# One-hots laid out entry by entry, list matmuls spread over the V pairs, gates and tile tables moved behind the one-hots

## The diff under test

The one-hot tiles change from [column, entry] to [entry, column] order. A matmul's two operands are then contiguous rows. So that VectorE still reads and writes neighbouring 16-bit pairs in its innermost dimension, each entry's place and token number is stored twice and broadcast over pairs of columns; the iota constants are no longer repeated per entry, and `const_h` shrinks from 840 KB to 84 KB. The mask is written in its own order instead of through a rearranged view. `list_block(0..3)` now follow V pairs 8, 9, 10 and 11. The four operations of the gates move from in front of the expert counts to behind the one-hots, and the list is finished before the tile tables instead of after them. The programs of SyncE, ScalarE and GpSimd are unchanged.

```diff
-        ohr = sb("onehot_r", [P, 2, P, KB], F16, zone)
-        oha = sb("onehot_a", [P, 2, NCOL, KB], F16, zone)
-        ohv = sb("onehot_v", [P, 2, NCOL, KB], F16, zone)
+        ohr = sb("onehot_r", [P, 2, KB, P], F16, zone)
+        oha = sb("onehot_a", [P, 2, KB, NCOL], F16, zone)
+        ohv = sb("onehot_v", [P, 2, KB, NCOL], F16, zone)
...
-        colA = sb("place_col", [P, 2 * NT], F16)
-        colR = sb("place_row", [P, 2 * NT], F16)
+        colA = sb("place_col", [P, 2 * NT, 2], F16)
+        colR = sb("place_row", [P, 2 * NT, 2], F16)
...
-                    ins = nc.tensor.matmul(ps_list, ohr[:, u % 2, :, k], ohv[:, u % 2, :, k],
+                    ins = nc.tensor.matmul(ps_list, ohr[:, u % 2, k], ohv[:, u % 2, k],
...
-                if i == 10:
-                    for u in range(NBLK):
-                        list_block(u)
+                if 0 <= i - 8 < NBLK:
+                    list_block(i - 8)
...
-            step(nc.vector.tensor_tensor(both_te, oh[:, :, 0, :], oh[:, :, 1, :], ALU.add))
+            step(nc.vector.tensor_tensor(both[:, :, :], oh[:, :, 0, :].rearrange("p t e -> p e t"),
+                                         oh[:, :, 1, :].rearrange("p t e -> p e t"), ALU.add))
...
             nc.vector.tensor_scalar(zst[:, 1:2], zst[:, 0:1], -SCALE, None, ALU.mult).then_inc(zneg_done, 1)
-            v.wait_ge(route_exp, 1)
-            step(nc.vector.tensor_reduce(c[2], prob[:, :, :], AX.X, ALU.add))
-            step(nc.vector.reciprocal(c[3], c[2]))
-            step(nc.vector.tensor_tensor(t8[:, :, :], both_te, prob[:, :, :], ALU.mult))
-            nc.vector.tensor_tensor(t8[:, :, :], t8[:, :, :], wide(c[3]), ALU.mult).then_inc(gates_done, 1)
...
-            step(nc.vector.tensor_copy(colA[:, :], pi))
-            step(nc.vector.scalar_tensor_tensor(colR[:, :], colA[:, :], -float(P), pf, ALU.mult, ALU.add))
+            twice = [P, 2 * NT, 2]
+            step(nc.vector.tensor_copy(colA[:, :, :], pi.unsqueeze(2).to_broadcast(twice)))
+            step(nc.vector.scalar_tensor_tensor(colR[:, :, :], colA[:, :, :], -float(P),
+                                                pf.unsqueeze(2).to_broadcast(twice), ALU.mult, ALU.add))
...
+            def pairs(rows):
+                return rows.rearrange("p k (c h) -> p k c h", h=2)
+            def iota(at, n):
+                return pairs(ch[:, at:at + n].unsqueeze(1).to_broadcast([P, KB, n]))
+            def per_row(col, n):
+                return col.unsqueeze(2).to_broadcast([P, KB, n // 2, 2])
...
-                nc.vector.tensor_tensor(ohr[:, u % 2], iota_r,
-                                        colR[:, k].unsqueeze(1).to_broadcast([P, P, KB]),
+                nc.vector.tensor_tensor(pairs(ohr[:, u % 2]), iota(C_IR, P), per_row(colR[:, k], P),
                                         ALU.is_equal).then_inc(rows_done, 1)
...
             for u in range(NBLK):
                 one_hots(u)
...
+            v.wait_ge(route_exp, 1)
+            step(nc.vector.tensor_reduce(c[2], prob[:, :, :], AX.X, ALU.add))
+            step(nc.vector.reciprocal(c[3], c[2]))
+            step(nc.vector.tensor_tensor(t8[:, :, :], both_te, prob[:, :, :], ALU.mult))
+            nc.vector.tensor_tensor(t8[:, :, :], t8[:, :, :], wide(c[3]), ALU.mult).then_inc(gates_done, 1)
+            v.wait_ge(listmm_done, NBLK)
+            pad = cf[:, C_PAD:C_PAD + NCOL]
+            step(nc.vector.scalar_tensor_tensor(idf[:, 0, :], ps_list, 0.0, pad, ALU.is_equal, ALU.mult))
+            step(nc.vector.scalar_tensor_tensor(idf[:, 1, :], ps_list, 0.0, idf[:, 0, :], ALU.is_le, ALU.add))
+            nc.vector.scalar_tensor_tensor(idt[:, :], ps_list, float(TOK // 2 - 1), idf[:, 1, :],
+                                           ALU.add, ALU.add).then_inc(list_done, 1)
...
             nc.vector.tensor_copy(tei[:, :], tef[:, :]).then_inc(tiles_done, 1)
 
-            v.wait_ge(listmm_done, NBLK)
-            pad = cf[:, C_PAD:C_PAD + NCOL]
...
-            nc.vector.scalar_tensor_tensor(idt[:, :], ps_list, float(TOK // 2 - 1), idf[:, 1, :],
-                                           ALU.add, ALU.add).then_inc(list_done, 1)
```

More of the change, by code:

```diff
@@ L52 @@
 C_B = 3 * P
-C_TOK, C_IA, C_IR = 0, 2 * NT, 2 * NT + NCOL * KB
-C_H = C_IR + P * KB
+C_TOK, C_IA, C_IR = 0, 4 * NT, 4 * NT + NCOL
+C_H = C_IR + P
 def build(nc, x, wlz, wvT, woT, b_o, w1T, w2T, const_f, const_b, const_h, zeros, out):
@@ L875, in _ @@
             v.wait_ge(xn_out, 16 * NJ)
-            iota_a = ch[:, C_IA:C_IA + NCOL * KB].rearrange("p (c k) -> p c k", k=KB)
-            iota_r = ch[:, C_IR:C_IR + P * KB].rearrange("p (r k) -> p r k", k=KB)
+            tok = ch[:, C_TOK:C_TOK + 4 * NT].rearrange("p (k h) -> p k h", h=2)
+            def pairs(rows):
[4 more added lines that the diff above has]
+                return col.unsqueeze(2).to_broadcast([P, KB, n // 2, 2])
             def one_hots(u):
@@ L883, in one_hots @@
                 k = slice(KB * u, KB * (u + 1))
-                nc.vector.tensor_tensor(oha[:, u % 2], iota_a,
-                                        colA[:, k].unsqueeze(1).to_broadcast([P, NCOL, KB]),
+                nc.vector.tensor_tensor(pairs(oha[:, u % 2]), iota(C_IA, NCOL), per_row(colA[:, k], NCOL),
                                         ALU.is_equal).then_inc(cols_done, 1)
-                nc.vector.tensor_tensor(ohr[:, u % 2], iota_r,
-                                        colR[:, k].unsqueeze(1).to_broadcast([P, P, KB]),
+                nc.vector.tensor_tensor(pairs(ohr[:, u % 2]), iota(C_IR, P), per_row(colR[:, k], P),
                                         ALU.is_equal).then_inc(rows_done, 1)
                 v.wait_ge(cols_done, u + 1)
-                nc.vector.tensor_tensor(ohv[:, u % 2], oha[:, u % 2],
-                                        ch[:, C_TOK + KB * u:C_TOK + KB * (u + 1)].unsqueeze(1).to_broadcast([P, NCOL, KB]),
+                nc.vector.tensor_tensor(pairs(ohv[:, u % 2]), pairs(oha[:, u % 2]), per_row(tok[:, k], NCOL),
                                         ALU.mult).then_inc(ohv_done, 1)
@@ L911, in _ @@
             nc.vector.tensor_copy(tei[:, :], tef[:, :]).then_inc(tiles_done, 1)
-            v.wait_ge(listmm_done, NBLK)
-            pad = cf[:, C_PAD:C_PAD + NCOL]
-            step(nc.vector.scalar_tensor_tensor(idf[:, 0, :], ps_list, 0.0, pad, ALU.is_equal, ALU.mult))
-            step(nc.vector.scalar_tensor_tensor(idf[:, 1, :], ps_list, 0.0, idf[:, 0, :], ALU.is_le, ALU.add))
-            nc.vector.scalar_tensor_tensor(idt[:, :], ps_list, float(TOK // 2 - 1), idf[:, 1, :],
-                                           ALU.add, ALU.add).then_inc(list_done, 1)
             def split_lo(n, place, q):
@@ L1002 @@
     ch = np.zeros((P, C_H), np.float16)
-    ch[:, C_TOK:C_TOK + 2 * NT] = np.repeat(tok + (tok >= 0), 2, axis=1)
-    ch[:, C_IA:C_IA + NCOL * KB] = np.repeat(np.arange(NCOL), KB)
-    ch[:, C_IR:C_IR + P * KB] = np.repeat(np.arange(P) + 1, KB)
+    ch[:, C_TOK:C_TOK + 4 * NT] = np.repeat(tok + (tok >= 0), 4, axis=1)
+    ch[:, C_IA:C_IA + NCOL] = np.arange(NCOL)
+    ch[:, C_IR:C_IR + P] = np.arange(P) + 1
     def laid(a, *order):
```

## The program it belongs to

```python
xn = layernorm(x)                                # x: 4 x 1024 x 256
z = softmax(xn @ W_A.T * 16**-0.5, axis=1)       # over the sequence, 16 heads
roll[b,h,i,j] = z[b,h,(i-j) % S] * (j <= i)
attn = (roll @ (xn @ W_V.T)) @ W_O.T + b_O
probs = softmax(xn @ router_w.T)                 # 8 experts
vals, idx = top_k(probs, 2)
for e in range(8):
    w = sum(where(idx == e, vals, 0))
    ffn += w * (gelu(xn @ w1[e].T) @ w2[e].T)    # 256 -> 1024 -> 256
out = x + attn + ffn
```

## Baseline

| what | before |
|---|---|
| median of 3 runs | 567.37 us (566.73 to 567.94) |
| the profiled execution | 566.64 us, its span 564.8 us |
| granted TensorE clock, mean | 0.983 |
| TensorE busy | 542.0 us (96%) |
| VectorE, ScalarE, GpSimd busy | 258.1, 269.2, 217.3 us |
| DMA moved | 91.65 MB |

### One profiled run, no edit

One profiled execution on the slowest core, in us unless ns is written; L12 is line 12 of the kernel. 1 busy time (PEld: TensorE's weight loads), 2 busy tenths in 40 slices (PEclk: granted clock), 3 DMA queues, 4 the chain that ended last, 5 costly groups with the idle time before them and its releaser, 6 DMA issues.

```text
span 564.8 us, 14898 instructions
## 1 busy us (share of the span) xinstructions
PE 542.0 (96%) x5602; PEld 486.0 (86%) x5602; DVE 258.1 (46%) x526; ACT 269.2 (48%) x497; POOL 217.3 (38%) x165
## 2 busy tenths in 40 slices
PE   8999998999999999999999999999999999999990
PEld 6888877889899999999899999999999988888880
DVE  5659832344344444444444444444444444444430
ACT  5956265444444444444444444444444444444330
POOL 1000040333263535163535345444444453636442
PEclk9999699999999999999999999999999999999996
DMA  9993758777676756676677666666765454324323
GB/s 371 369 288 54 263 184 271 195 200 217 181 183 147 179 142 179 207 169 154 162 166 171 158 180 161 169 140 192 160 168 123 89 101 87 57 40 77 50 52 40
DMA packets 60231, 91.65 MB, mean 162 GB/s; under 512 B 8560, under 2 KB 38896, under 8 KB 59824
## 3 DMA queue, kind: packets, MB, share of 16 engines
q1 hardware_dynamic: 42432, 63.56, 35.6%
q0 software_dynamic: 17728, 27.04, 26.8%
HBM read 71.81 MB, written 23.50 MB: 169 GB/s over the span
## 4 chain that ended last, share of the span: by engine, by line
PE 86%; DMA 8%; issue 1%; DVE 1%; ACT 1%; SPq 1%; POOL 0%; DVEq 0%; POOLq 0%; ACTq 0%
PE bank L701 29%; PE bank L728 10%; PE bank L730 10%; PE bank L729 10%; PE bank L661 9%; PE bank L564 5%; PE bank L683 5%; DMA x_normed<-x 2%; DMA out<-attn_rows 2%; PE bank L609 2%; PE bank L551 2%; DMA toeplitz<-z_reversed 2%; DMA out<-y,list 2%; PE bank L597 1%; PE bank L675 1%
## 5 line engine op out<-in xcount | busy, mean ns | idle before, releaser
L512 ACT ACTIVATE gelu<-bank 128x512 f32<-128x512 f32 x136 | 81.2, 597 | 221.9 <-PE bank L701 220.7
L701 PE MATMUL bank<-xT_split,w1s 128*128 128x256 bf16 x1632 | 183.7, 273 | 1.3 <-issue 1.3
L374 POOL DMA_INDIRECT out<-y,list x68 | 112.0, 1647 | 179.8 <-DMA out<-attn_rows 92.5
L701 PEld LDWEIGHTS bank<-xT_split,w1s 128*128 x1632 | 159.6, 98 | 19.8 <-issue 1.3
L730 PE MATMUL bank<-w2s,gelu_lo 128*128 x544 | 148.3, 273 | 0.0
L729 PE MATMUL bank<-w2s,gelu_hi 128*128 x544 | 148.3, 273 | 0.0
L728 PE MATMUL bank<-w2s,gelu_hi 128*128 x544 | 148.3, 273 | 0.0
L948 DVE TENSOR_TENSOR gelu_lo<-gelu,gelu_hi 128x512 bf16<-128x512 f32 x136 | 94.2, 693 | 116.3 <-ACT gelu_hi L513 116.3
L353 POOL DMA_INDIRECT x_sorted<-xn_table,list x72 | 81.0, 1124 | 74.8 <-DVE list L917 46.5
L965 DVE TENSOR_SCALAR y<-bank,gate 128x256 f32<-128x256 f32 x68 | 32.6, 483 | 105.1 <-PE bank L730 82.9
L513 ACT ACTIVATE gelu_hi<-bank 128x512 bf16<-128x512 f32 x136 | 80.5, 592 | 0.0
(11 more groups left out here) (114 smaller groups left out, 418.9 us busy)
## 6 DMA issues: line engine op xcount, KB each, us to landing
toeplitz<-z_reversed SPq DMA_DIRECT2D x32, 1024.0 KB, 7.0
w_stage<-w1T SPq DMA_DIRECT2D x16, 512.0 KB, 4.2
w_stage<-w2T SPq DMA_DIRECT2D x16, 512.0 KB, 5.6
x_normed<-x SPq DMA_DIRECT2D x8, 512.0 KB, 6.9
xn_table<-x_normed SPq DMA_DIRECT2D x8, 512.0 KB, 12.6
out<-attn_rows POOLq DMA_DIRECT2D x16, 256.0 KB
x_sorted<-xn_table,list POOLq DMA_INDIRECT x72, 3.3
out<-y,list POOLq DMA_INDIRECT x68
```

What stands on the lines that cost most here:

```text
L374: nc.gpsimd.indirect_dma_start(out=out[:, :], out_offset=bass.IndirectOffsetOnAxis(ap=idt[:, 2 * n + m:2 * n + m + 1], axis=0), in_=y[:, m ...
L512: nc.scalar.activation(act[:, q % 2, :], ps_h[q][:, :], ACT.Gelu)
L701: ins = nc.tensor.matmul(o, w1s[:, e, wl, k, c * P:(c + 1) * P], xT[:, xl, k, :], start=(k == 0 and wl + xl == 0), stop=(k == KD - 1 and w ...
```

## A guess before measuring

TensorE, busy 96%, bounds the kernel, but late gates delay SyncE's weights, z and the gather; the list's 8 us gain is eaten and rows come 5.5 us late, shifting everything after: 573.0 us, range 569.3 to 579.0.

## Measured

Run time went up by 2.3%.

The changed kernel takes 587.88 us (median of 6 runs, 580.00 to 592.49) beside 567.65 us before (6 runs on the same chips). Some executions of every kernel here, the one before included, take 11 to 18 us longer with a lower mean granted clock (about 0.95 instead of 0.98), and the ratios, and the times given for the experiments, leave them out. The ratio is 1.0233, 95% interval 1.019 to 1.0275: slower, by about 13 us. The forecast was 573.0 us, at most 579.0.

What follows compares the result with a forecast made beforehand.

Steps and rivals of the forecast that it cites:

- The list's gain, about 8 us: List matmuls on TensorE: 60 ns each instead of 155, read contiguously and spread over four V pairs, saving about 8 us.
- SyncE's chain: SyncE's issue order behind the gates: gates done at 63.7 instead of 46.3, stores until 68, weights 69 to 73, z to 74.7.
- ScalarE held up by the weight pieces until 73.5 us, TensorE out of V pairs at 65.: Between V pairs: ScalarE stands at the first weight split until 73.5 us, and TensorE runs out of pairs at 65.
- z landed at 77.4, by the 2.7 us it took before: The z transfer: issued 73 to 74.7 us, landed at 77.4, taking the 2.7 us measured in the kernel before.
- The rows 3.3 us after the gather's issue: GpSimd's first gather, waiting for z: rows 3.3 us and two issues later, at 82 to 83 us.
- Everything after the turn shifts by the same: From the turn of x on: rows come 5.5 us late against its 77.07 start, and everything after shifts.
- The other ways out: Alternatives to the forecast time: SyncE's chain through empty queues, 562 us, or one-hots at half pace, 8 us more.
- One-hots at half their pace: New one-hot patterns on VectorE at half their pace would shift everything by 8 us more.
- A short chain through empty queues: SyncE's chain runs quicker, rows land before TensorE finishes its pairs, about 5 us of gain stay: 562 us; faster 0.08.

## Review

### Why the direction was right and the size too small

The main cause of the outcome is that the gates were moved behind the one-hots while SyncE, which issues in program order, still waits for them ahead of its other loads: its wait ended at 63.9 us instead of 46.3, and the weight pieces, z, the Toeplitz loads and the gather came 11 to 16 us later. The gates moved alone, in the kernel before, made it 2.35% slower (583 us); the same change with the gates left in front is 0.5% faster (ratio 0.9948, 0.9918 to 0.9979); and with late gates, but their stores issued behind the Toeplitz loads, it took 571.5 us instead of 580.0. The Trainium skill says in "DMA: Bandwidth & Descriptors", section "Anatomy of one DMA — SWDGE (gpsimd) path", that DMA engines do not wait on semaphores and that every such wait is spent on the issuing sequencer before dispatch. The trace agrees: the weight pieces, whose own condition was met at 50.2 us, were issued from 69.2, and from 51.1 where the gate stores stood behind them.

The forecast was this chain, worth 573.0 us, where the profiled execution took 580.0. The wait was right; three sizes behind it were too small or left out: how long z takes to land, how long the gathered rows take, and the clock of the V pair after the turn of x.

Point by point:

- *The list's gain, about 8 us.* Right in kind, a little large. A list matmul went from 155 to 37 ns (60 were forecast, an estimate for which no row was given). With the gates left in front, TensorE finished V pair 14 at 70.3 instead of 77.07 us, 6.8 us early. Only 2.2 us of it reach the first convolution, as the gathered rows and a V pair at half clock take the rest. The 155 ns did not change with the granted clock: before the change the first block of 16 ran from 57.40 to 59.97 us at a clock of 1.00, 2.57 us, and the last two took 2.55 and 2.56 us at 0.50. The layout of the reads, not the clock, set it.
- *SyncE's chain.* Right to within 0.3 us at its start: gates forecast at 63.7 and done at 63.9, weights forecast from 69 and issued from 69.2, z forecast at 73 and issued at 73.1.
- *ScalarE held up by the weight pieces until 73.5 us, TensorE out of V pairs at 65.* Right: the next V split began at 73.9, and TensorE stood still from 64.8 to 74.5. It cost nothing: TensorE was through with its pairs at 80.7, 7.2 us before the rows came.
- *z landed at 77.4, by the 2.7 us it took before.* This is the first step that failed. It landed at about 79.5. Before the change the pieces had been issued between 53.4 and 57.2 us, and z from 58.8; now z's issue began 0.05 us after the last of these 2 MB of pieces. z took 4.4 us after its last issue, and 1.9 us with the weight pieces ahead of the gate stores, thus long through. Cost: 2.1 us, of which 0.4 because the issue of z itself ended later than forecast (75.1 instead of 74.7).
- *The rows 3.3 us after the gather's issue.* This failed too, by more. The 3.3 us was the median over all 72 gather issues of the kernel before; this same gather took 4.0 us there from its second issue, 6.9 us behind the Toeplitz loads:

```profile
71.09 1.00 POOL L353 DMA_INDIRECT x_sorted<-xn_table,list  x1 [0.30 <-issue]
```

  Now the second issue stands 1.4 us behind two Toeplitz loads of 1 MB each, and its rows took 6.0 us. They took 5.8 with the weight pieces issued ahead of the gate stores (1.3 us behind the Toeplitz loads) and 5.9 with the gates left in front (3.5 us behind them). With the Toeplitz loads and all that follows them on SyncE held back until the rows were there they took 2.9, and 3.0 with the gate stores issued behind the Toeplitz loads, where the second issue came 13 us behind these. Cost: 2.7 us against the forecast. A further 1.0 us went between the landing of z and the first gather issue, which the sum had left out; against that it counted almost 2 us for the two issues, where 1.3 passed from the first to the second. Together these make the turn of x 10.8 us late where 5.5 were forecast.
- *Everything after the turn shifts by the same.* This failed as well, and what it left out was the clock. While TensorE stood waiting the granted clock fell, and the next V pair ran at half speed. In the changed kernel (columns: stretch, its us, busy us of TensorE, its weight loads, VectorE, ScalarE and GpSimd with the instructions, granted clock, DMA share, GB/s):

```profile
60.00:64.80 4.80, 4.80 (x45) 3.83 (x42) 4.59 (x12) 0.00 (x0) 0.00 (x0) 1.00 0.00 0
64.80:69.00 4.20, 0.04 (x1) 0.00 (x0) 2.37 (x7) 0.00 (x0) 0.00 (x0) 0.91 0.49 31
69.00:74.50 5.50, 0.00 (x0) 0.00 (x0) 0.50 (x1) 1.58 (x3) 0.00 (x0) 0.50 0.71 200
74.50:78.30 3.80, 3.79 (x9) 2.83 (x10) 1.95 (x2) 3.29 (x5) 0.00 (x0) 0.50 0.95 306
...
87.90:92.20 4.30, 4.30 (x13) 3.39 (x13) 0.00 (x0) 0.00 (x0) 0.00 (x0) 0.51 0.86 316
```

  The first V pair after the long stall, and the one after the turn of x, ran at 0.50 and 0.51, which is 1.2 of 2.4 GHz. Only the second stands on the path: from the turn of x to the first convolution passed 5.35 us instead of 3.24, 2.1 more. (The clock does not fall in every such wait: with the Toeplitz loads held back TensorE waited 3.3 us for the rows and the V pair behind it took 1.73 us; with the gates in front it waited 3.1 us and the pair took 3.10.) That gives 10.8 + 2.1 = 12.9 us at the first convolution, and the span grew by 13.3.
- *The other ways out.* The queues were not empty while z and the gathered rows were on their way: the mean busy share of the DMA engines was 0.95 from 74.5 to 78.3 us and 0.94 from 80.7 to 87.8. One-hots at half their pace did not happen either: the row one-hots take 1.22 us in both layouts.

So the wait was as forecast, and the terms behind it were sized from a kernel in which the same transfers were issued further apart, the gather's from a median of other gathers. A short chain through empty queues, the way in which the change might still have won, was the opposite of what happened: once SyncE was late, it issued its transfers one right behind the other.

### What to carry to other kernels

Before an operation is moved later, look which queue waits for it in program order, and what stands behind that wait: an operation with much slack of its own can hold back transfers that have none. When a sequencer's start slips, its transfers are issued back to back, so a landing time taken from the spaced-out trace is too short; here a gather took 4.0 us from its second issue, issued 6.9 us behind 2 MB of loads, and 6.0 us when issued 1.4 us behind them. And an engine that is made to wait pays twice where its clock falls in the wait, here 2.1 us on top of 10.8.

### What the runs showed of the hardware

- A TensorE matmul of a 128x128 f16 weight tile and 78 columns, both read with a step of 32 bytes, took 155 ns at a granted clock of 1.00 and at 0.50, and 37 ns read contiguously at 1.00. Which of the two operands costs it no run here separates. The Trainium skill, "SBUF — State Buffer", section "Door 1: The DMA port swizzle (why `[64,N]` ≈ `[32,N]`)", states that reads within one 16-byte line run at full bandwidth and each step to a new line pays. The trace agrees for a step of two such lines: 4.2 times the time.
- VectorE compares and multiplies 16-bit rows against a value broadcast over pairs at the pace of the old layout (1.22 us for 128x2048), so storing each value twice was enough. A mask of 128x256 written in its own order from rearranged inputs took 0.59 us, instead of 1.29 through a rearranged output.
- Eight stores of 16 KB cost SyncE 4.21 us of issue with empty queues and 8.06 us, in one trace, with the first two Toeplitz loads, 2 MB, issued 1.4 us ahead of them.
- z, four stores of 72 KB, landed 4.4 us after its last issue right behind four loads of 512 KB, and 1.9 us after it with those loads long through.
